# Taking the neighbour matrix's product ahead of the second aggregation

**Profile.** One profiled execution on the slowest core, in us unless ns is written; L12 is line 12 of the kernel. 1 busy time (PEld: TensorE's weight loads), 2 busy tenths in 40 slices (PEclk: granted clock), 3 DMA queues, 4 the chain that ended last, 5 costly groups with the idle time before them and its releaser, 6 DMA issues. The chain is left out here.

```text
span 2392.9 us, 35675 instructions
## 1 busy us (share of the span) xinstructions
PE 2009.4 (84%) x8716; PEld 1279.8 (53%) x8716; DVE 1416.6 (59%) x3001; ACT 1020.9 (43%) x3220; POOL 1027.6 (43%) x1051
## 2 busy tenths in 40 slices
PE   5957888888887625259999999897899999999998
PEld 4745666666665313124433444354346888888544
DVE  6646888988888762476666656577852222222343
ACT  2325777777776603465666656344001111111000
POOL 1037777777772404257777777300001111111331
PEclk9978999999999657779999999999999999999999
DMA  5547888888883734777777777785316999999652
GB/s 147 124 151 240 243 246 237 244 239 241 244 235 94 287 107 99 192 249 223 224 224 225 223 223 225 246 283 180 123 53 214 361 368 365 366 366 364 226 191 88
DMA packets 276214, 537.31 MB, mean 225 GB/s; under 512 B 43507, under 2 KB 121947, under 8 KB 275859
## 3 DMA queue, kind: packets, MB, share of 16 engines
q0 software_dynamic: 80544, 261.97, 37.4%
q1 hardware_dynamic: 177043, 240.65, 29.5%
q10 hardware_dynamic: 18464, 32.84, 4.0%
HBM read 449.56 MB, written 86.57 MB: 224 GB/s over the span
## 5 line engine op out<-in xcount | busy, mean ns | idle before, releaser
L852 POOL DMA_INDIRECT g_G<-tab,src_of_item x440 | 445.6, 1013 | 178.6 <-issue 109.1
L917 PE MATMUL g_psA<-g_G,g_oh 128*128 128x261 f32 x1760 | 444.1, 399 | 61.7 <-DVE g_G L1067 48.7
L1222 PE MATMUL g_psA<-g_G,g_oh 128*128 x832 | 387.5, 608 | 76.2 <-SPq L1178 69.0
L1162 POOL DMA_INDIRECT g_G<-tab,src_of_tile x392 | 371.0, 946 | 165.7 <-issue 82.0
L974 ACT ACTIVATE g_G<-g_G 128x64 f32<-128x64 f32 x1760 | 425.1, 336 | 0.0
L1265 DVE TENSOR_TENSOR acc<-acc,g_psA 128x512 f32 x416 | 285.7, 687 | 186.1 <-PE g_psA L1222 145.4
L917 PEld LDWEIGHTS g_psA<-g_G,g_oh 128*128 128x128 f32 x1760 | 327.0, 194 | 125.5 <-DVE g_G L1067 62.4
L1222 PEld LDWEIGHTS g_psA<-g_G,g_oh 128*128 128x128 f32 x832 | 146.4, 190 | 294.4 <-issue 293.1
L2441 PE MATMUL mo_bank<-mo_xT,mo_w 128*128 128x128 f32 x2304 | 269.1, 275 | 0.3 <-ACT mo_xT L2478 0.3
L2344 POOL DMA_INDIRECT mo_g<-tab,mo_slot x72 | 68.1, 946 | 456.9 <-PE mo_bank L2431 325.0
L2441 PEld LDWEIGHTS mo_bank<-mo_xT,mo_w 128*128 128x128 f32 x2304 | 263.0, 192 | 1.0 <-ACT mo_xT L2478 0.5
(11 more groups left out here) (425 smaller groups left out, 2532.4 us busy)
## 6 DMA issues: line engine op xcount, KB each, us to landing
mo_w<-in_L_ffn_w SPq DMA_DIRECT2D x216, 512.0 KB, 8.5
ys<-mo_y ACTq DMA_DIRECT2D x72, 256.0 KB, 5.6
g_ot<-reld SPq DMA_DIRECT2D x27, 512.0 KB, 5.8
ys<-sg_zeros SPq DMA_DIRECT2D x24, 512.0 KB, 4.5
g_G<-tab,src_of_item POOLq DMA_INDIRECT x440
g_pen<-pend SPq DMA_DIRECT2D x216, 32.0 KB
tab<-fi_row SPq DMA_DIRECT2D x25, 261.0 KB, 2.7
xmid<-at_x SPq DMA_DIRECT2D x25, 256.0 KB, 5.1
```

Source lines behind the costliest of these rows:

```text
L852: q.indirect_dma_start(G[:, j % RING, :], None, tab0, bass.IndirectOffsetOnAxis(K.src[:, j:j + 1], 0)).then_inc(gs[g % 3], 16)
L917: ins = tens.matmul(psA[u][:, f, 0:HW], oh[:, n % OR, h, :], G[:, r + h, f * HW:(f + 1) * HW], start=(h == 0), stop=(h == SUP - 1))
L1162: g.indirect_dma_start(G[:, (j + 1) % MR, :], None, table, bass.IndirectOffsetOnAxis(K.src1[:, j:j + 1], 0)).then_inc(got[j % MR], 16)
L1222: tens.matmul(psA[n % MB][:], oh[:, n % MO, :], G[:, ds(tile1 % MR, 1), :].rearrange("p o d -> p (o d)"), start=True, stop=True).then_inc( ...
```

**Starting point.**

- median of 3 runs: 2387.2 us (2382.2 to 2387.81)
- profiled execution, first to last instruction: 2392.9 us, mean granted clock 0.934
- busy over the whole span: PE 2009.4 us, DVE 1416.6 us, ACT 1020.9 us, Pool 1027.6 us
- last loop of `phase_experts0`: first DVE instruction at 994.74 us, last ACT instruction starts at 1029.63 us
- `phase_mean`: first gather starts at 1033.65 us, the last is issued in the stretch up to 1526 us
- `phase_sage`: first load and the fill of zeros start at 1534.96 us; first matmul of `phase_moe` at 1676.61 us
- last statistics of x in `phase_sage`: DVE at 1658.69 us
- weight loads in `phase_route0`: the last is issued at 860.01 us; SyncE then waits 43.3 us for the other engines
- table loads of ACT in `phase_sage`: 13, of 1283 ns each
- Pool adding two 128x512 tiles (`phase_attend`): 1.27 us each

**Computes.**

```python
def _L1_gnn_ref(x, edge_index, W_l, W_r, b):
    src, dst = edge_index
    agg = jax.ops.segment_sum(x[src], dst, num_segments=n)
    deg = jax.ops.segment_sum(jnp.ones((src.shape[0],), x.dtype), dst, num_segments=n)
    mean = agg / jnp.maximum(deg, 1.0)[:, None]
    h = mean @ W_l + b + x @ W_r
    return h * jax.nn.sigmoid(h)

x = x + _L0_gnn_ref(_layernorm(x), edge_index, ...)
x = x + _L0_ffn_ref(_layernorm(x)[None], ...)[0]
x = x + _L1_gnn_ref(_layernorm(x), edge_index, L1_gnn_W_l, L1_gnn_W_r, L1_gnn_b)
x = x + _L1_ffn_ref(_layernorm(x)[None], L1_ffn_gate_w, ...)[0]
```

**Patch.**

`W_l` is applied to the normalised rows before they are gathered: the last loop of `phase_experts0` now also transposes each tile on PE, copies it back on ACT, multiplies it by `W_l`, copies the product to `msg` on DVE and stores that in `tab2`. The transposed rows stay in SBUF (`own`), and `phase_mean` multiplies them by `W_r` without loading and transposing them; it has six PSUM buffers for the sums in place of four. `phase_sage` has no product by `W_l` any more: DVE scales the sums and adds `own`, Pool adds the residual, ACT applies the norm, and buffers and steps are set anew. The fill of `ys` with zeros moves from `phase_sage` to `phase_route0`, and the load of `sw2` from `phase_moe` to the end of `phase_mean`.

```diff
@@ -243,28 +243,28 @@
         K.nrel1 = sb("negrel_of_tile", [P, NIT1])
         K.blk1 = sb("blk_of_tile", [1, NIT1], I32)
         K.rdeg = sb("rdeg", [P, NT, 1])
+        acc = sb("acc", [P, NT, RW])
+        own = acc[:, :, 0:D]
         with (nc.sbuf_tensor("src_of_item", [P, NIT * SUP], I32) as K.src,
               nc.sbuf_tensor("rel_of_item", [P, NIT * SUP], F32) as K.rel,
               nc.sbuf_tensor("blk_of_item", [1, NIT], I32) as K.blk,
-              nc.sbuf_tensor("a3", [P, NT, 3, H0], BF16) as K.a3,
-              nc.sbuf_tensor("acc", [P, NT, RW], F32) as acc):
+              nc.sbuf_tensor("a3", [P, NT, 3, H0], BF16) as K.a3):
             phase_first(nc, K, a, tab0, esrc, edst, reld, pend, pqd, acc)
             phase_gat(nc, K, tab0, reld, pend, pqd, acc)
-            with nc.sbuf_tensor("logits0", [P, NT, E0], F32) as lg:
-                phase_attend(nc, K, a, acc, xmid, tab1, lg)
-                ew = Experts0(nc)
-                with ew:
-                    phase_route0(nc, K, lg, tab1, a, ew)
-                    phase_experts0(nc, K, a, tab1, xmid, ew, acc, tab2)
+        with nc.sbuf_tensor("logits0", [P, NT, E0], F32) as lg:
+            phase_attend(nc, K, a, acc, xmid, tab1, lg)
+            ew = Experts0(nc)
...
+        phase_moe(nc, K, a, xmid, tab3, xsh, ys, own, s13, s2, best, tix, out)
 
 
...
@@ -1115,7 +1115,7 @@
 
 MR = 32
 MO = 8
-MB = 4
+MB = 6
 MT = 4
 OWN_AT = NIT1 // NT
 assert MR & (MR - 1) == 0 and MR > NX
@@ -1129,10 +1129,7 @@
         far = p.sb("far", [P, MT, P])
         wr = s13[:, 1]
         bb = s13[:, 0, 3, :]
-        xr = p.sb("xr", [P, 2, D])
-        xrT = s13[:, 0, 1:3, :]
         psA = [p.ps(f"psA{u}", [P, D]) for u in range(MB)]
-        psU = [p.ps(f"psU{u}", [P, D]) for u in range(2)]
         psP = [p.ps(f"psP{u}", [P, D]) for u in range(2)]
         got = [p.gather_sem(f"got{q}") for q in range(MR)]
...
@@ -1166,20 +1160,10 @@
         def _(s):
             s.dma_start(wr, a["L1_gnn_W_r"].rearrange("(k p) d -> p k d", p=P)).then_inc(wl, 16)
             s.dma_start(bb, a["L1_gnn_b"].partition_broadcast(P)).then_inc(wl, 16)
-
-            def own_load(i):
-                wait(s, turned, i - 1)
-                s.dma_start(xr[:, i % 2, :], table[i * P:(i + 1) * P, :]).then_inc(xl[i % 2], 16)
-
-            own_load(0)
-            own_load(1)
             for j in range(NET):
                 s.wait_ge(got[j % MR], (j // MR) * 16 + 16)
                 s.sem_inc(landed, 1)
-                i, r = divmod(j - 10, OWN_AT)
...
+            s.dma_start(s2[:], a["L1_ffn_sw2"].rearrange("(k p) d -> p k d", p=P)).then_inc(early, 16)
             s.dma_start(s13[0:E1, 0, 0, :], a["L1_ffn_gate_w"]).then_inc(early, 16)
             s.wait_ge(early, 32)
...
@@ -1202,11 +1186,6 @@
                 if n + 1 < NIT1:
                     distance(n + 1)
                 onehot(n)
-                i = own_tile(n, 9)
-                if i is not None:
-                    c.wait_ge(turned, i + 1)
-                    wait(c, prod, i - 1)
-                    sc.activation(xrT[:, i % 2, :], psU[i % 2][:], ACT.Copy).then_inc(copied, 1)
 
         @b.tensor
         def _(t):
@@ -1222,20 +1201,11 @@
                 tens.matmul(psA[n % MB][:], oh[:, n % MO, :], G[:, ds(tile1 % MR, 1), :].rearrange("p o d -> p (o d)"),
                             start=True, stop=True).then_inc(summed, 1)
 
-            def turn(i):
-                u = i % 2
-                t.wait_ge(xl[u], 16 * (i // 2) + 16)
-                wait(t, copied, i - 1)
-                for kt in range(KT):
-                    ins = tens.transpose(psU[u][:, kt * P:(kt + 1) * P], xr[:, u, kt * P:(kt + 1) * P], K.ident[:])
-                ins.then_inc(turned, 1)
-
             def product(i):
                 u = i % 2
-                t.wait_ge(copied, i + 1)
                 wait(t, kept, i - 1)
                 for kt in range(KT):
-                    ins = tens.matmul(psP[u][:], xrT[:, u, kt * P:(kt + 1) * P], wr[:, kt, :],
+                    ins = tens.matmul(psP[u][:], own[:, i, kt * P:(kt + 1) * P], wr[:, kt, :],
                                       start=(kt == 0), stop=(kt == KT - 1))
                 ins.then_inc(prod, 1)
 
@@ -1245,8 +1215,6 @@
                 ahead = home(n + 1) if n + 1 < NIT1 else None
                 item(n, at)
                 at = ahead
-                if own_tile(n, 2) is not None:
-                    turn(own_tile(n, 2))
                 if own_tile(n, 12) is not None:
                     product(own_tile(n, 12))
 
...
@@ -1599,7 +1571,12 @@
             s.wait_ge(tv, 4)
             s.dma_start(tab1[:, D:D + E0].rearrange("(t p) e -> p t e", p=P), v_[:]).then_inc(st, 16)
             loaded = ew.load(s, a, ws)
+            s.wait_ge(zr, 1)
+            for k in range(NOV // 2):
+                s.dma_start(ys[(E1 + 2 * k) * P:(E1 + 2 * k + 2) * P, :].rearrange("(j p) d -> p j d", p=P),
+                            zeros[:]).then_inc(zs, 16)
             s.wait_ge(st, 16)
+            s.wait_ge(zs, 16 * (NOV // 2))
             s.wait_ge(ws, loaded)
 
         @b.scalar
@@ -1751,12 +1728,13 @@
             vv.tensor_copy(ew.ix[:], ps[0][:, 0:2 * E0])
 
 
-def phase_experts0(nc, K, a, tab1, xmid, ew, acc, tab2):
+def phase_experts0(nc, K, a, tab1, xmid, ew, xm, tab2):
 
...
+        wl = p.sb("wl", [P, KT, D])
+        msg = p.sb("msg", [P, MQ, D])
         ln = Norm(p, nc)
         normed = p.sem("normed")
+        wld = p.sem("wld")
...
@@ -1778,9 +1762,15 @@
 
         @b.sync
         def _(s):
+            s.dma_start(wl[:], a["L1_gnn_W_l"].rearrange("(k p) d -> p k d", p=P)).then_inc(wld, 16)
             s.wait_ge(sca, 16 * HC * E0)
             for n in range(NT):
                 s.dma_start(xm[:, n, :], xmid[n * P:(n + 1) * P, :]).then_inc(xl[n], 16)
+            for n in range(NT):
+                s.wait_ge(md, n + 1)
+                s.dma_start(tab2[n * P:(n + 1) * P, :], msg[:, n % MQ, :]).then_inc(stored[n % MQ], 16)
+            for q in range(MQ):
+                s.wait_ge(stored[q], 16 * len(range(q, NT, MQ)))
 
         @b.gpsimd
         def _(q):
@@ -1826,6 +1816,23 @@
                     wait(t, yb, HC * e + c - 1)
                     tens.matmul(psY[c][:], hT[:, u, c * P:(c + 1) * P], w2[:, e, :],
                                 start=True, stop=True).then_inc(yd, 1)
+            t.wait_ge(wld, 16)
+            t.wait_ge(yb, HC * E0)
+            for n in range(NT + 1):
+                if n < NT:
+                    t.wait_ge(normed, n + 1)
+                    wait(t, cn, n - 1)
+                    for kt in range(KT):
+                        ins = tens.transpose(psT[n % 2][:, kt * P:(kt + 1) * P], xm[:, n, kt * P:(kt + 1) * P], K.ident[:])
+                    ins.then_inc(tn, 1)
+                m = n - 1
+                if m >= 0:
+                    t.wait_ge(cn, m + 1)
+                    wait(t, md, m - 1)
+                    for kt in range(KT):
+                        ins = tens.matmul(psY[m % 2][:], xm[:, m, kt * P:(kt + 1) * P], wl[:, kt, :],
+                                          start=(kt == 0), stop=(kt == KT - 1))
+                    ins.then_inc(mp, 1)
 
         @b.scalar
         def _(c_):
@@ -1854,9 +1861,8 @@
                                          scale=ln.scale(m % 2)).then_inc(normed, 1)
                 m = n - 2
                 if m >= 0:
-                    c_.wait_ge(normed, m + 1)
-                    c_.dma_start(tab2[m * P:(m + 1) * P, :], xm[:, m, :]).then_inc(stored, 16)
-            c_.wait_ge(stored, 16 * NT)
+                    c_.wait_ge(tn, m + 1)
+                    nc.scalar.activation(xm[:, m, :], psT[m % 2][:], ACT.Copy).then_inc(cn, 1)
 
         @b.vector
         def _(v):
@@ -1865,12 +1871,17 @@
                     v.wait_ge(yd, HC * e + c + 1)
                     wait(v, sca, 16 * HC * (e - 1))
                     nc.vector.tensor_tensor(y[:, e % 2, c, :], psY[c][:], b2[:, e, :], ALU.add).then_inc(yb, 1)
-            for n in range(NT + 1):
+            for n in range(NT + 3):
                 if n < NT:
                     v.wait_ge(xl[n], 16)
                     ln.stats(v, n, n % 2, xm[:, n, :])
-                if n:
+                if 1 <= n <= NT:
                     ln.finish(v, n - 1, (n - 1) % 2, normed)
+                m = n - 3
+                if m >= 0:
+                    v.wait_ge(mp, m + 1)
+                    wait(v, stored[m % MQ], 16 * (m // MQ))
+                    nc.vector.tensor_copy(msg[:, m % MQ, :], psY[m % 2][:]).then_inc(md, 1)
 
 
 GRP = (5, 5, 5, 5, 3, 2)
@@ -1879,63 +1890,51 @@
 assert sum(GSET) == NT
 
 
-def phase_sage(nc, K, a, acc, own, xmid, tab3, ys, s13, s2, top, tix):
-
-
-
-
-    XB = 4
+def phase_sage(nc, K, a, acc, own, xmid, tab3, s13, top, tix):
+
+    XB = 6
+    HB = 3
     NB = 3
-    ZT = NOV // (NT - 1)
-    assert ZT * (NT - 1) == NOV
...
@@ -1957,33 +1957,32 @@
         b = p.block(K.counted)
 
         @b.gpsimd
```

(155 more changed lines are left out.)

22 lines of the change are left out of this document (7 added, 15 removed).

**After the run.** Run time went up by 1.9%.

The changed kernel takes 2436.05 us (median of 4 runs, 2430.76 to 2437.8), the kernel before 2385.85 us on the same chip (4 runs). The ratio is 1.0191, with a 95% interval of 1.0173 to 1.021: about 50 us slower.

The account below looks back on a forecast made before the run. The prediction took PE to limit the normalising loop, Pool the mean phase and DVE the sage phase. Its terms summed as 2387 + 74 - 1 - 43 + 1 + 2 = 2420 us, with a range of 2403 to 2436.

Parts of the forecast that it names:

- The loop: Normalising loop: PE becomes the limit; 39 us from DVE's first instruction to the first gather become 113, +74 us.
- The mean phase: Mean phase: Pool's 392 gathers fill its 492 us; removed transposes and copies lie beside them, about -1 us.
- The sage phase: Sage phase: product and transposes go, DVE sets the pace at 2.75 us a tile; 97 to 99 us, -43 us.
- The zeros: Fill moved into a phase where SyncE waited 43 us, long enough for nearly all 12.6 MB: +1 us.
- The colder last phase: Last phase: it starts with a colder PE, +2 us.
- The forecast's way to a faster kernel: Product overlaps loads and norm far better, sage phase drops to DVE's bare 80 us: about 2378 us; faster had chance 0.04.

**Why the forecast of a slower kernel held, and which of its terms were mis-sized.**

The main cause: the product by the neighbour matrix now stands in a loop in which PE sets the pace and no gather may start, and there it costs what it takes on PE. The normalising loop grew from 41.6 to 109.6 us, +68.0 us, one tile every 3.88 us, while the sage phase, which gave the product up, shrank by only 22.9 us, from 141.7 to 118.8 us. In the old place much of the product ran beside DVE's work: with three quarters of it left out there, the phase fell by 22.2 us; with three quarters left out in the new place, the loop fell by 38.3 us. The other 29.7 us by which the loop grew are the last quarter, the transposes, their copies and DVE's copy of the product, which no run took apart.

The order of the work in the new sage phase added to the loss, but is not its main cause: with the gate scores read one step later and the norm ahead of the copy, that phase fell to 97.8 us, and the kernel still took 2419.97 us against 2389.94 us for the kernel before. Handing the norm to ACT, as it was written, cost more than it gave: with the norm put back on DVE alone, the sage phase took 111.2 us, 7.6 us less. Handing the residual to Pool was not tried by itself.

- **The loop, forecast +74 us, measured +68.0.** The step was that eight matmuls and four transposes a tile make PE the limit, 102 us and 3 us for the cold start. The limit holds: with one of four slices of the product, the loop fell to 71.3 us. The size was too high: from its first transposition to its last matmul PE took 99.7 us, cold start included, and not 105. The forecast's 113 us held 8 us more, for which it named no source; measured are 107.0 us, with 3.5 us before PE's first work and 3.9 us behind its last. The granted clock was 0.50 in the first 10 us and 0.94 in the next ten; the first product took 4.65 us and the others 3.60 us. The granted clock of 0.50 is the 1.2 GHz level, 1.00 the 2.4 GHz level. The Trainium skill, "TensorE: Matmul & The Clock Gate", section "What's actually happening", tells of the same two levels, half for an idle PE and full for a busy one, and the trace agrees: four transposes take 1.11 us in the sage phase at 0.50 and 0.60 us in the loop at 1.00.
- **The mean phase, forecast -1 us, measured -0.8.** The gathers came every 1.25 us before and after, whatever PE had to do beside them. Taking 100 transposes, 25 copies and 25 loads out, and giving the sums six PSUM buffers, moved nothing.
- **The sage phase, forecast -43 us, measured -22.9.** This is the step that failed: that DVE's 2.75 us a tile, 10 us of waits around the square roots and 18 us of start and tail make up the phase. DVE's pace was nearly right, 2.56 us a tile between stops, though scaling alone took 988 ns in place of the 747 ns counted on. The waits and the tail were sized too small, and the cause is ACT's program order. The gate matmuls, which began at half clock, took 4.9 us in place of 3.65; ACT stood 6.07 us before them, and the square root of the next tiles was queued behind: two stops, in which DVE waited 8.8 and 10.2 us, and 20.9 us of such waits in the phase in place of 10. With the gate scores read one step later they came to 11.2 us, and the phase fell by 13.7 us. In the tail the norm waited for the copy, the copy for the transposition: 27.9 us in place of 17.9 in the kernel before. With the norm ahead of the copy as well, the tail took 22.4 us and the phase 97.8 us. That this is the forecast's 97 to 99 us is in part luck: DVE's pace was some 5 us shorter over 25 tiles (64 us for 69), the waits came to 9.3 us for 10, and start and tail took what is left, some 24 us for 18.
- **PE at half clock in the sage phase** had no term. With PE kept busy by idle transposes, the granted clock went from 0.59 to 0.93 and the phase fell by 6.3 us: half clock makes the gate and the tail longer, and it is the smaller part.
- **The zeros, forecast +1 us.** No cost can be told from the spread: from SyncE's first store in that phase to the loop's first load it took 147.6 and 149.7 us in the two profiles with the fill in its old place, and 148.4 to 149.5 us in the six with it in the new one.
- **The colder last phase, forecast +2 us, measured -2.0.** This step failed too: PE was as cold there before the change. The granted clock was 0.50 over the phase's first 5.4 us in the kernel before and 0.52 over 5.7 us in the changed one. The 2.0 us less come from one fall of the clock that only the profile of the kernel before has: after a stop of 3.00 us for DVE, eight matmuls took 6.63 us at 0.54, where the changed kernel took 3.70 us at 1.00 after a stop of 2.98 us. The kernel before with three quarters of its product left out took 3.70 us there as well, after 2.97 us, so the fall is not the change's doing. Without those 2.9 us the phase's 716.3 us would be 713.4, and the changed kernel and its variants with as many turns took 713.3 to 714.3. Why the clock fell in that one execution stays open.
- **Sum.** Against the stretches the terms missed by -6 us in the loop, +20 in the sage phase, -4 in the last phase and -3 ahead of the loop, together 8 us (40.7 against 33). The median lies 16 us above the forecast. Of the other 8 us nearly all is the profile of the kernel before: its span is 2392.9 us, where the 2387 us that the forecast starts from is a span of 2385.4 (a timed figure lies 1.8 us above its span). So errors of both signs met in the sum, and that it came nearer than its sage term is luck.

The forecast's way to a faster kernel had two halves: that the product overlaps the norm far better than its matmuls allow, and that the sage phase goes to DVE's bare time. Neither came about: the product hid the loads and the norm wholly and still set the loop, and the sage phase stood at 118.8 us with 72 us of DVE's work in it.

**What to carry to other kernels.**

Ask for each piece of work that is moved what runs beside it in the old place and in the new one. Here three quarters of a product gave back 22.2 us where another engine worked beside it, and cost 38.3 us in a stretch where its engine had been idle and everything behind waited for the whole result.

When a step is handed to another engine, or the steps are set anew, look at what stands ahead of each instruction in its engine's program. In this kernel ACT, waiting 6.07 us for the gate, also held back a square root of 0.30 us that DVE needed, and the norm, once on ACT, stood behind a copy that waited for PE, 2.50 us a tile.

**What the runs showed of the hardware that was not expected.**

DVE's scaling with both large operands in SBUF took 0.73 to 0.75 us in the six tiles in which no addition of Pool was running when it started, and 1.04 to 1.16 us in the 19 in which one was. Its mean rose to 988 ns from the 747 ns that it took with one operand in PSUM, about 6 us over 25 tiles. DVE's statistics, with one input, kept 0.68 us beside the same additions. From the changed kernel's order of time:

```profile
1609.16 0.68 DVE L2103 BATCH_NORM_STATS2 sg_bst<-acc 128x6 f32<-128x512 f32 x1
1609.38 1.26 POOL L1964 TENSOR_TENSOR acc<-sg_sg,sg_xt 128x512 f32<-128x512 f32 x1 [1.29 <-DVE sg_sg L2099]
...
1610.15 1.04 DVE L2086 SCALAR_TENSOR_TENSOR sg_h<-acc,rdeg 128x512 f32<-128x512 f32 x1
...
1612.71 1.04 DVE L2086 SCALAR_TENSOR_TENSOR sg_h<-acc,rdeg 128x512 f32<-128x512 f32 x1
```

The scaling starts while Pool's addition runs (until 1610.64 us) and ends 0.55 us after it. It also goes the other way: the one addition that started while a scaling was running (1604.49 us, 0.23 us into it) took 1.63 us in place of 1.26. No run took the additions away. The Trainium skill, "SBUF — State Buffer", section "SBUF: two separate sides", states that a DVE instruction with two SBUF inputs and a GpSimd instruction that reads SBUF exclude each other on a shared pair of ports, and that the later one is held up until the other has done. The trace agrees in which instruction is held up; by an estimate from its 0.73 us alone, a wait until the very end would have it end 0.73 us after the addition, and it was 0.55.

The fill of zeros landed 10.6 us after its issue where it now stands, against 4.5 us before, as its 24 stores are issued within 27 us of each other. SyncE waited 8.9 us for the last of them and then 11.0 us for PE, so no other engine waited for it.
